# Expert blocks of 128 rows instead of 256, second-layer weights resident, attention rows loaded as they come

## The chip, the cores and the metric

The kernel runs on one core of a Trainium2 chip. The core has five engines with instruction streams of their own: TensorE (PE, matmuls, its weight loads listed as PEld), VectorE (DVE), ScalarE (ACT), GpSimd (POOL) and SyncE (SP, which here only issues transfers), and 16 DMA engines. They wait for one another through semaphores. SBUF is the on-chip memory of 128 partitions, PSUM the memory that matmuls write. The metric is the device time of one execution in microseconds (us): 2957.8 for the kernel before, the median of 3 runs (2953.08 to 2962.84).

## The reference

Input x is 4096 tokens of 256 features. It is normalised over the features, and the result goes both to attention (16 heads of 16) and to a mixture of 8 experts, of which each token uses the one with the highest score.

```
xn  = layernorm(x)
qkv = xn @ Wqkv + bqkv                      # q, k, v: 16 heads x 16 each
att = softmax(q k^T / sqrt(16)) v           # 4096 x 4096 scores for each head
a   = att @ Wout + bout
e   = argmax(xn @ wr + br)                  # one expert of 8 for each token
h   = gelu(xn @ w1[e] + b1[e])              # 256 -> 1024
y   = h @ w2[e] + b2[e]                     # 1024 -> 256
out = x + a + y
```

All inputs are float32.

## The kernel before

The instructions of each engine are written out in the order in which they run; loops (`Fori`) are loops on the chip, and every wait is explicit. `sp`, `pe`, `act`, `dve` and `pool` are the five engines.

**Attention.** A unit is one head and 512 queries: 128 units, software-pipelined in `step(i, t)`, unit s = 2 i + t, some 19 us each. For each unit TensorE computes scores twice (for the row maxima, L538, and transposed for the exponentials, L529), VectorE takes the maxima (L853), ScalarE the exponentials (L733), TensorE multiplies by the values (L556). The results of a unit are copied to `pv_sb`; SP spreads them over the partitions (`load_sums`, 8 DMAs, L375), POOL adds the parts and divides by the sums of the exponentials (`scale`, L1033 to L1039), and SP stores them to DRAM (`store_rows`, L382). The units of head 15, 120 to 127, end the loop; with each of them the rows of 512 tokens are complete for all heads.

**Projection.** `load_rows(b)` (L428) loads the rows of 512 tokens from DRAM into `oT`, two DMAs of 256 KB each; `project(n)` (L621) multiplies a tile of 128 tokens by `Wout`, two matmuls of 256 columns; VectorE adds it to x (L935), and SP stores the sums to DRAM in five pieces (L449), the last when all 32 tiles are added.

**Experts.** The tokens are sorted by expert (early in the attention loop) into blocks of RB = 256 slots. Each expert's last block is padded, so there are S / RB + 7 = 23 blocks, and `block_expert` holds the expert of each. For block b:
- POOL gathers the normalised rows of its tokens by an indirect DMA for each 128 rows (`gather`, L1072), two blocks ahead, and the sums of its tokens (`gather_sums`, L1079); it scatters the result to the output (`scatter`, L1087);
- TensorE transposes the rows (`turn_block`, L634; VectorE copies them, L929), one block ahead, then computes the hidden layer (`hidden`, L645: 8 slices of 128 features x 2 halves of the inputs; weights `w1_sb` stationary, the block's RB columns moving; ScalarE applies bias and gelu, L753) and the output (`output`, L656: for each 128 rows 8 matmuls, `hT` stationary and 256 columns of `w2_sb` moving);
- VectorE adds the bias (L944) and the sums (L948);
- SP loads both weight matrices of the expert (1 MB each) and two biases (`load_expert`, L431 to L436) two blocks ahead, into two buffers each, when the block in the buffer has been copied (`y_copied`). It first loads the expert's number from `block_expert` into a register.

On TensorE the order is: transposes of block 0, projection, then for each block b hidden(b), transposes of b + 1, output(b). On POOL: gather 0, gather 1, the last two `scale`, a wait for all five stores of sums, `gather_sums` 0 and 1, then for each b gather(b + 2), scatter(b), gather_sums(b + 2).

SBUF is shared out again: `w1_sb` and `w2_sb` lie in the values of the attention (`v_all`, 32 KB a partition), `hT` and `y_sb` in `big` (32 KB), the gathered rows in `keys`.

Of the kernel before, what the change touches and what calls it, by code (L numbers as in the profile page):

```python
# [11 lines left out]
P = 128  # L12
# [42 lines left out]
RB = 256  # L55
# [26 lines left out]
def build(nc, x, w_qk, w_vr, b_qk, b_vr, w_out, b_out, w1, b1, w2, b2,  # L82
          c_ident, c_identh, c_before, c_ones, c_heads, c_shift, c_route, c_tokens, out):
    ctx = ExitStack()
    with ctx:
# [21 lines left out]
        big = sb("big", [P, KH * S])  # L107
# [3 lines left out]
        v_all = sb("v_all", [P, H, KT, D])  # L111


        v_flat = v_all[:, :, :, :].rearrange("p h k d -> p (h k d)")
        w1_sb = v_flat[:, 0:2 * KH * F].rearrange("p (b k f) -> p b k f", b=2, k=KH)
        w2_sb = v_flat[:, 2 * KH * F:2 * KH * F + 2 * FT * E].rearrange("p (b f e) -> p b f e", b=2, f=FT)
        hT = big[:, 0:2 * FT * RB].rearrange("p (b f r) -> p b f r", b=2, f=FT)
        at = 2 * FT * RB
        y_sb = big[:, at:at + 2 * RT * E].rearrange("p (b r e) -> p b r e", b=2, r=RT)
        sums_g = wide[:, 0:GBUFS * RT, :].rearrange("p (b r) e -> p b r e", b=GBUFS)  # L120
        b1_all = sb("b1_all", [P, N_EXPERTS * FT])
# [29 lines left out]
        rows_g = keys[:, 0, :].bitcast(F32).rearrange("p (b r e) -> p b r e", b=GBUFS, r=RT)  # L151
        xgT = v_unit[:, 0, :, :].rearrange("p k c -> p (k c)").rearrange("p (b k r) -> p b k r", b=2, k=KH)
# [12 lines left out]
        wvr_sb = sb("wvr_sb", [P, KH, E + N_EXPERTS])  # L165
        wout_sb = sb("wout_sb", [P, KH, E])
# [99 lines left out]
        w_ready = [sem(f"w_ready{n}") for n in range(2)]  # L266
# [17 lines left out]
        W_BLOCK = 4 * DMA  # L284
# [8 lines left out]
        def _(sp):  # L293
# [124 lines left out]
            step(62, 0)  # L418
            step(62, 1, ahead=False)
            step(63, 0, ahead=False)  # L420
            store_rows(UNITS - 2)
            load_sums(UNITS - 1, 0)
            store_rows(UNITS - 1)

# [6 lines left out]
            def load_expert(b, t):  # L431
                e = sp.value_load(block_expert[0:1, bass.ds(b, 1)], min_val=0, max_val=N_EXPERTS - 1)
                sp.dma_start(w1_sb[:, t, :, :], w1[bass.ds(e, 1), :, :, :].rearrange("x p k f -> (x p) k f")).then_inc(w_ready[t], 16)
# [29 lines left out]
        def _(pe):  # L463
# [691 lines left out]
```

## Time and profile before

| | us |
|---|---|
| median of 3 runs | 2957.8 |
| profiled execution | 2957.92 |
| its span, first to last instruction | 2956.1 |
| TensorE busy (matmuls) | 2855.2 (97%) |
| VectorE busy | 2511.7 (85%) |
| ScalarE busy | 2384.3 (81%) |
| POOL busy | 1102.1 (37%) |
| attention: last values on TensorE | about 2575 |
| experts: first to last matmul | 2618.7 to 2947.1 |

The busy times are of the whole span. The last 380 us are another kernel, as it were: VectorE and ScalarE are busy in 1 to 3 tenths there, TensorE in 9, and the DMA engines in 5 to 6 where the attention needs 2 to 3. Times in the rows further down are microseconds from the span's start. PE rows are records of the profiler; a matmul with float32 operands leaves two of them, and the duration of one is longer than the distance to the next, since they are pipelined. "[idle before <- releaser]" is how long the engine had done nothing before a row, and what it waited for.

### The profile page before, as it was taken

Reading aid. Unit: us, or ns where it says so; the run is one execution under the profiler, and the core shown is the slowest. Engines: PE = TensorE matmul, PEld = TensorE weight load, DVE = VectorE, ACT = ScalarE, POOL = GpSimd, SP = SyncE. Lnnn points to the kernel's source line nnn. Section 1 sums busy time; section 2 is a strip of 40 time slices with the busy share of each in tenths; the row PEclk is TensorE's granted clock in tenths of the full one; section 3 lists DMA queues with packets and bytes.
Section 4 is the critical chain, followed back from the end, with each engine's and each line's share of the span. In section 5 each row is a group of like instructions: output and inputs, shape, how many; then the busy total and the mean of one; then the engine's idle time right before and its main releaser. Section 6 shows DMA issues by size and latency. Waiting matters only on the chain.

```text
span 2956.1 us, 102026 instructions
## 1 busy us (share of the span) xinstructions
PE 2855.2 (97%) x26610; PEld 1132.3 (38%) x26610; DVE 2511.7 (85%) x2472; ACT 2384.3 (81%) x4562; POOL 1102.1 (37%) x2872
## 2 busy tenths in 40 slices
PE   6989999999999999999999999999999999899998
PEld 3423333333333333333333333333333333288887
DVE  6689999999999999999999999999999999321111
ACT  5469999999999999999999999999999999712221
POOL 1114444444444444444333333333333333334443
PEclk9979999999999999999999999999999999999999
DMA  7413333333332323333322322222223233265564
GB/s 226 119 34 65 64 64 64 63 63 63 63 63 61 61 62 61 64 64 64 64 64 63 63 63 63 64 61 61 61 62 64 64 64 64 72 232 201 204 208 144
DMA packets 315806, 250.84 MB, mean 85 GB/s; under 512 B 250097, under 2 KB 291319, under 8 KB 297591
## 3 DMA queue, kind: packets, MB, share of 16 engines
q1 hardware_dynamic: 308122, 234.10, 32.8%
q0 software_dynamic: 7648, 16.29, 1.8%
q8 instruction: 19, 0.31, 0.0%
q14 instruction: 17, 0.14, 0.0%
HBM read 186.77 MB, written 31.24 MB: 74 GB/s over the span
## 4 chain that ended last, share of the span: by engine, by line
PE 93%; DVE 3%; issue 2%; DMA 1%; ACT 0%; SPq 0%; POOL 0%; ACTq 0%; POOLq 0%; DVEq 0%
PE pv L556 38%; PE st L529 37%; PE ring L645 5%; PE st L656 5%; PE ring L538 3%; PE ring L498 2%; DVE chunk_max L853 2%; PE ring L621 1%; PE st L470 0%; DVE stats L793 0%; DMA b_sb<-b 0%; PE st L634 0%; DMA wide<-o_rows 0%; ACT big L733 0%; PE ring L481 0%
## 5 line engine op out<-in xcount | busy, mean ns | idle before, releaser
L853 DVE TENSOR_REDUCE chunk_max<-ring 128x1 f32<-128x1024 f32 x2048 | 2377.6, 1218 | 44.5 <-PE ring L538 28.3
L733 ACT ACTIVATE big<-st 128x512 f32<-128x512 f32 x4096 | 2184.2, 599 | 194.6 <-PE st L529 123.2
L556 PE MATMUL pv<-big,v_unit 128*32 128x256 f32 x16384 | 1286.6, 391 | 31.9 <-ACT pv_sb L726 31.6
L529 PE MATMUL st<-queries,keys 51*128 51x512 f16 x4096 | 1269.6, 382 | 12.4 <-issue 10.9
L538 PE MATMUL ring<-keys,queries 48*128 48x512 f16 x4096 | 1267.9, 383 | 5.8 <-DVE chunk_max L853 5.7
L529 PEld LDWEIGHTS st<-queries,keys 51*128 51x128 f16 x4096 | 333.4, 93 | 994.8 <-issue 886.5
L556 PEld LDWEIGHTS pv<-big,v_unit 128*32 128x32 f32 x16384 | 339.9, 108 | 618.7 <-issue 607.3
L1033 POOL TENSOR_TENSOR o_pairs<-o_in 128x256 f32<-128x256 f32 x128 | 93.4, 730 | 782.0 <-DMA o_in<-pv_sb 782.0
L538 PEld LDWEIGHTS ring<-keys,queries 48*128 48x128 f16 x4096 | 341.6, 93 | 67.3 <-issue 57.9
L753 ACT ACTIVATE big<-ring,b_sb 128x256 f32<-128x256 f32 x184 | 77.1, 471 | 241.8 <-PE ring L645 241.7
L990 POOL TENSOR_TENSOR v_unit<-v_all,bvr_sb 128x512 f32 (+1 forms) x128 | 162.6, 1270 | 49.4 <-issue 33.5
L645 PE MATMUL ring<-v_unit,v_all 128*128 128x256 f32 x736 | 162.8, 379 | 0.9 <-DVE x_sb L935 0.5
L656 PE MATMUL st<-v_all,big 128*128 128x256 f32 x736 | 162.7, 379 | 0.0
L929 DVE COPY v_unit<-st 128x512 f32<-128x512 f32 x23 | 15.9, 692 | 166.8 <-PE st L634 166.8
L1027 POOL TENSOR_TENSOR inv_sum<-inv_rest,inv_sum 128x64 f32<-128x64 f32 x384 | 123.0, 320 | 70.4 <-POOL inv_rest L1025 70.4
L1023 POOL TENSOR_TENSOR inv_rest<-o_sum,inv_sum 128x64 f32<-128x64 f32 x384 | 122.7, 320 | 69.1 <-POOL inv_sum L1027 45.7
L645 PEld LDWEIGHTS ring<-v_unit,v_all 128*128 128x128 f32 x736 | 139.7, 190 | 20.6 <-DVE x_sb L935 0.9
L656 PEld LDWEIGHTS st<-v_all,big 128*128 128x128 f32 x736 | 138.1, 190 | 17.9
L944 DVE TENSOR_TENSOR big<-st,b_sb 128x512 f32<-128x512 f32 x23 | 15.9, 692 | 148.2 <-PE st L656 148.2
L1025 POOL TENSOR_SCALAR inv_rest<-inv_rest 128x64 f32<-128x64 f32 x384 | 93.3, 243 | 74.9 <-POOL inv_rest L1023 74.9
L1020 POOL TENSOR_SCALAR inv_sum<-o_sum 128x64 int32<-128x64 int32 x128 | 31.1, 243 | 205.8 <-DMA o_rows<-o_out 205.0
L1087 POOL DMA_INDIRECT out<-big,block_tokens x46 | 46.5, 1011 | 155.5 <-DVE big L948 146.7
(102 smaller groups left out, 957.5 us busy)
## 6 DMA issues: line engine op xcount, KB each, us to landing
keys<-k_parts SPq DMA_DIRECT2D x256, 256.0 KB
v_all<-w SPq DMA_DIRECT2D x46, 1024.0 KB, 6.7
keys<-k_parts SPq DMA_DIRECT2D x256, 128.0 KB
o_in<-pv_sb SPq DMA_DIRECT2D x1024, 32.0 KB
queries<-max_parts SPq DMA_DIRECT2D x384, 1.0 KB
x_sb<-x SPq DMA_DIRECT2D x4, 1024.0 KB, 9.5
xn_rows<-wide SPq DMA_DIRECT2D x4, 1024.0 KB, 4.5
q_parts<-wide SPq DMA_DIRECT2D x16, 256.0 KB, 2.7
```

Of the source, the lines that this page charges most:

```text
L529: nc.tensor.matmul(st[:, j % STBUFS, :], keys[LOW:LOW_END, t, j * P:(j + 1) * P], queries[LOW:LOW_END, t, :], start=True, stop=True).then_ ...
L538: ins = nc.tensor.matmul(ring[:, c % 2, half, :], queries[0:SPLIT_ROWS, t, qt * P:(qt + 1) * P], keys[0:SPLIT_ROWS, t, kc * KCHUNK + half ...
L556: last = nc.tensor.matmul(pv[c:c + VCOL, lo:hi], v_unit[:, t, j, :], probs[:, j % PBUFS, lo:hi], start=(j < 4 and lo == 0), stop=(j >= KT ...
L645: last = nc.tensor.matmul(bank(f // 2)[:, (f % 2) * RB:(f % 2 + 1) * RB], w1_sb[:, t, k, f * P:(f + 1) * P], xgT[:, t, k, :], start=(k == ...
L656: last = nc.tensor.matmul(st[:, 1 + t, r * E:(r + 1) * E], hT[:, t, f, r * P:(r + 1) * P], w2_sb[:, t, f, :], start=(f == 0), stop=(f == F ...
L733: nc.scalar.activation(probs[:, j % PBUFS, :], st[:, j % STBUFS, :], ACT.Exp, scale=0.25).then_inc(st_taken, 1)
L853: nc.vector.tensor_reduce(chunk_max[:, t, c // NKC, c % NKC:c % NKC + 1], ring[:, c % 2, :, :].rearrange("p a b -> p (a b)"), axis=X_AXIS, ...
L990: nc.gpsimd.tensor_tensor(v_unit[:, to, :, 0:D], v_all[:, bass.ds(head, 1), :, :].rearrange("p h k d -> p (h k) d"), bvr_sb[:, bass.ds(hea ...
L1023: nc.gpsimd.tensor_tensor(inv_rest[:, :], total, inv_sum[:, :], ALU.mult).then_inc(inv_ready, 1)
L1025: nc.gpsimd.tensor_scalar(inv_rest[:, :], inv_rest[:, :], -1.0, 2.0, ALU.mult, ALU.add).then_inc(inv_ready, 1)
L1027: nc.gpsimd.tensor_tensor(inv_sum[:, :], inv_rest[:, :], inv_sum[:, :], ALU.mult).then_inc(inv_ready, 1)
L1033: nc.gpsimd.tensor_tensor(o_pairs[:, :, :, :], o_in[:, :, 0:2, :], o_in[:, :, 2:4, :], ALU.add).then_inc(pairs_summed, 1)
```

## The change

- RB is 128: 39 blocks of 128 slots. The hidden layer's matmuls have 128 moving columns instead of 256; the output is 8 matmuls a block instead of 16, of the same shape; each gather, sum and scatter is one indirect DMA a block.
- The second-layer weights of all 8 experts lie in SBUF (64 KB a partition, in the place of `v_all` and `big`, now one tensor `main`). Experts 0 to 3 are loaded once the values have been read for the last time, experts 4 to 7 at the end of the attention, ahead of the stores of sums in SP's queue. `output` picks its expert by a register, which TensorE loads from `block_expert` between `hidden` and the next block's transposes. Output 0 waits for all eight.
- SP loads only the first-layer weights for each block (when the hidden layer two blocks before is done) and the biases (when that block's bias has been added).
- `load_rows(b)` is issued as units end, between the last steps of SP; the last sums of the attention are no longer behind the loads of rows and of an expert's four transfers.
- `w1_sb` moves to `keys`, `hT` to `v_unit`, the gathered rows and their transposes to `wqk_sb` and `wvr_sb`, `y_sb` to `wide`.

```diff
-RB = 256
+RB = 128
...
-        big = sb("big", [P, KH * S])
+        main = sb("main", [P, H * KT * D + KH * S])
+        big = main[:, H * KT * D:]
...
+        w2_all = main[:, :].rearrange("p (n f e) -> p n f e", n=N_EXPERTS, f=FT)
...
+            def load_w1(b, t):
+                e = expert_of(b)
+                sp.dma_start(w1_sb[:, t, :, :], w1[bass.ds(e, 1), :, :, :].rearrange("x p k f -> (x p) k f")).then_inc(w1_loaded[t], 16)
+
+            def load_biases(b, t):
+                e = expert_of(b)
+                sp.dma_start(b1_sb[:, t, :], b1_all[:, bass.ds(e * FT, FT)]).then_inc(biases_loaded[t], 16)
+                sp.dma_start(b2_sb[:, t, :], b2[bass.ds(e, 1), :].rearrange("x e -> (x e)").partition_broadcast(P)).then_inc(biases_loaded[t], 16)
+
+            def load_w2(lo, hi):
+                for e in range(lo, hi):
+                    sp.dma_start(w2_all[:, e, :, :], w2[e, :, :, :]).then_inc(w2_loaded, 16)
+
             step(62, 0)
             step(62, 1, ahead=False)
+            for b in range(3):
+                load_rows(b)
             step(63, 0, ahead=False)
-            store_rows(UNITS - 2)
-            load_sums(UNITS - 1, 0)
-            store_rows(UNITS - 1)
...
+            load_rows(3)
             sp.wait_ge(v_unit_ready, UNITS)
-            load_expert(0, 0)
-            for b in range(NQB - 1):
-                load_rows(b)
+            load_w2(0, N_EXPERTS // 2)
+            store_rows(UNITS - 2)
+            load_rows(4)
+            load_sums(UNITS - 1, 0)
+            load_rows(5)
+            store_rows(UNITS - 1)
+            load_w1(0, 0)
             load_sums(UNITS, 1)
-            load_expert(1, 1)
+            load_rows(6)
+            load_w1(1, 1)
+            for t in range(2):
+                load_biases(t, t)
             store_rows(UNITS)
             load_rows(NQB - 1)
+            load_w2(N_EXPERTS // 2, N_EXPERTS)
 
             for lo, hi in SUM_STORES:
...
             def expert_step(b, t):
-                wait_alone(sp, y_copied, b + 1, sp_turns)
-                load_expert(b + 2, t)
+                wait_alone(sp, h_ready, (FT // 2) * (b + 1), sp_turns)
+                load_w1(b + 2, t)
+                wait_alone(sp, y_biased, b + 1, sp_turns)
+                load_biases(b + 2, t)
...
-                wait(pe, w_ready[t], W_BLOCK * (i + 1))
+                wait(pe, w1_loaded[t], DMA * (i + 1))
...
                         last = nc.tensor.matmul(st[:, 1 + t, r * E:(r + 1) * E], hT[:, t, f, r * P:(r + 1) * P],
-                                                w2_sb[:, t, f, :], start=(f == 0), stop=(f == FT - 1))
+                                                w2_all[:, bass.ds(e, 1), f, :].rearrange("p n e -> p (n e)"), start=(f == 0), stop=(f == FT - 1))
...
                 hidden(b, t, GBUFS // 2 * i + u // 2)
+                e = pe.value_load(block_expert[0:1, bass.ds(b, 1)], min_val=0, max_val=N_EXPERTS - 1)
                 if ahead:
                     turn_block(i, u + 1)
-                output(b, t)
+                if isinstance(b, int) and b == 0:
+                    pe.wait_ge(w2_loaded, N_EXPERTS * DMA)
+                output(b, t, e)
```

The order of TensorE in one of the first blocks, before: hidden layer, transposes of the next block, output (MATMUL rows are instructions here, not the profiler's records; `v_all` holds both weight matrices, `v_unit` the transposed rows, `big` the hidden activations).

```order
L645 MATMUL ring<-v_unit,v_all 128x256 x16
L634 MATMUL st<-ident,keys 128x128 x4
L656 MATMUL st<-v_all,big 128x256 x16
L645 MATMUL ring<-v_unit,v_all 128x256 x16
L634 MATMUL st<-ident,keys 128x128 x4
```

And the same place now (`keys` holds the first-layer weights, `main` those of the second layer, ISA rows are register instructions).

```order
L665 MATMUL ring<-wvr_sb,keys 128x128 x16
L683 TENSOR_LOAD block_expert
L683 ISA x2
L654 MATMUL st<-ident,wqk_sb 128x128 x2
L676 ISA
L676 MATMUL st<-main,v_unit 128x256
L676 ISA
L676 MATMUL st<-main,v_unit 128x256
```

The hidden layer keeps 16 matmuls with half the columns, the output has 8 instead of 16, each behind a register instruction, and a register is loaded from SBUF in between.

SP's queue at the end of the attention before, from the last store but two of rows on (`o_rows<-o_out` is `store_rows`, `o_in<-pv_sb` is `load_sums`, `wide<-o_rows` is `load_rows`, `v_all<-w` a weight matrix).

```order
L382 DMA o_rows<-o_out 16x8x64
L432 TENSOR_LOAD block_expert
L432 ISA x2
L433 ISA
L433 DMA v_all<-w 128x2048
L434 DMA v_all<-w 128x2048
L435 ISA
L435 DMA b_sb<-b_all 128x8
L436 ISA
L436 DMA b_sb<-b 128x256
L428 DMA wide<-o_rows 128x512 x14
L375 DMA o_in<-pv_sb 128x1x64 x8
```

And now, from the load of rows 7 on (`main<-w` are second-layer weights, `sum_rows<-x_sb` the stores of sums).

```order
L384 DMA o_rows<-o_out 16x8x64
L423 DMA wide<-o_rows 128x512 x2
L440 DMA main<-w 128x2048 x4
L467 DMA sum_rows<-x_sb 128x8x256 x3
L467 DMA sum_rows<-x_sb 128x6x256
L467 DMA sum_rows<-x_sb 128x2x256
```

The 14 transfers of rows that stood ahead of the last load of sums have moved to before and behind it, and four weight matrices stand ahead of the stores of sums.

## Rows read from the trace of the kernel before

**Rows 1.** The page, costliest groups: line engine op, count | busy us, mean ns | idle before

```profile
L753 ACT ACTIVATE big<-ring,b_sb 128x256 f32<-128x256 f32 x184 | 77.1, 471 | 241.8 <-PE ring L645 241.7
...
L656 PE MATMUL st<-v_all,big 128*128 128x256 f32 x736 | 162.7, 379 | 0.0
```

**Rows 2.** The chain of waits from 2570: start us, length us, what.

```profile
2578.91 8.80 DMA wide<-o_rows
2587.76 30.43 PE ring L621 x128
2618.69 7.17 PE ring L645 x32
...
2947.11 0.70 DVE big L944
```

**Rows 3.** Timeline of one block: start us, us, engine, line, operation [idle before <- releaser].

```profile
2740.16 7.07 PE L656 MATMUL st<-v_all,big 128*128 128x256 f32 x32
...
2747.06 7.07 PE L645 MATMUL ring<-v_unit,v_all 128*128 128x256 f32 x32
...
2748.24 0.69 DVE L948 TENSOR_TENSOR big<-big,wide 128x512 f32<-128x512 f32 x1 [0.29 <-DVE big L944]
...
2749.84 0.34 SPq L433 DMA_DIRECT2D v_all<-w  x1
2749.85 1.02 POOL L1087 DMA_INDIRECT out<-big,block_tokens  x1 [6.04 <-DVE big L948]
...
2752.48 0.98 POOL L1079 DMA_INDIRECT wide<-sum_rows,block_tokens  x1 [0.30 <-issue]
...
2753.97 0.60 PE L634 MATMUL st<-ident,keys 128*128 128x128 f32 x4
...
2754.41 2.76 PE L656 MATMUL st<-v_all,big 128*128 128x256 f32 x12
...
2754.74 0.20 POOL L1069 COPY block_tokens<-slot_tok 128x2 int32 x1
2755.72 0.97 POOL L1072 DMA_INDIRECT keys<-xn_rows,block_tokens  x1 [0.79 <-POOL block_tokens L1069]
```

**Rows 4.** The column sums' weight loads: count, ns min/median/max, first and last start.

```profile
L488 PEld LDWEIGHTS pv<-ones,v_all x16: 190/192/192, 33.4 to 35.0; 128*128 128x128 f32 x16
```

**Rows 5.** The register loads of SP, line L432, same columns.

```profile
L432 SPq TENSOR_LOAD <-block_expert x23: 263/268/742, 2574.8 to 2920.7; - x23
```

**Rows 6.** DMA issues, KB each, us to landing; landing of the gathers, L1072.

```profile
v_all<-w SPq DMA_DIRECT2D x46, 1024.0 KB, 6.7
...
DMA to landing us min/median/max: 2.9/3.8/6.2
```

**Rows 7.** Timeline at the end of the attention and of the projection.

```profile
2560.43 5.11 SPq L375 DMA_DIRECT2D o_in<-pv_sb  x8
...
2567.28 0.73 POOL L1033 TENSOR_TENSOR o_pairs<-o_in 128x256 f32<-128x256 f32 x1 [3.79 <-DMA o_in<-pv_sb]
...
2575.16 0.60 ACT L726 ACTIVATE pv_sb<-pv 128x512 f32<-128x512 f32 x1 [1.46 <-PE pv L556]
...
2587.45 5.17 SPq L375 DMA_DIRECT2D o_in<-pv_sb  x8
...
2598.17 0.72 POOL L1033 TENSOR_TENSOR o_pairs<-o_in 128x256 f32<-128x256 f32 x1 [24.16 <-DMA o_in<-pv_sb]
...
2604.97 0.62 SPq L382 DMA_DIRECT2D o_rows<-o_out  x1
...
2606.91 1.62 SPq L428 DMA_DIRECT2D wide<-o_rows  x2
...
2623.57 1.00 POOL L1079 DMA_INDIRECT wide<-sum_rows,block_tokens  x1 [18.70 <-DMA sum_rows<-x_sb]
```

**Rows 8.** Windows: us, busy of PE, PEld, DVE, ACT, POOL, clock, DMA share, GB/s.

```profile
2587.00:2592.00 5.00, 4.25 (x10) 3.44 (x11) 0.85 (x2) 0.00 (x0) 0.00 (x0) 0.50 1.06 399
...
2610.00:2615.00 5.00, 5.00 (x25) 4.38 (x24) 2.37 (x6) 0.00 (x0) 0.00 (x0) 1.00 1.04 361
```

More of the change, by code:

```diff
@@ L265, in build @@
         slot_tok_loaded = sem("slot_tok_loaded")
-        w_ready = [sem(f"w_ready{n}") for n in range(2)]
+        w1_loaded = [sem(f"w1_loaded{n}") for n in range(2)]
+        w2_loaded = sem("w2_loaded")
+        biases_loaded = [sem(f"biases_loaded{n}") for n in range(2)]
         gather_ready = sem("gather_ready")
@@ L283, in build @@
         W_LOADS = 14
-        W_BLOCK = 4 * DMA
+        BIASES = 2 * DMA
         A_LOADS = 4 * DMA
@@ new lines, in load_w2 @@
+            def load_w2(lo, hi):
+                for e in range(lo, hi):
+                    sp.dma_start(w2_all[:, e, :, :], w2[e, :, :, :]).then_inc(w2_loaded, 16)
+            step(62, 0)
+            step(62, 1, ahead=False)
+            for b in range(3):
+                load_rows(b)
+            step(63, 0, ahead=False)
+            load_rows(3)
+            sp.wait_ge(v_unit_ready, UNITS)
+            load_w2(0, N_EXPERTS // 2)
+            store_rows(UNITS - 2)
+            load_rows(4)
@@ L648, in hidden, with output @@
                         last.then_inc(h_ready, 1)
-            def output(b, t):
+            def output(b, t, e):
                 wait(pe, y_copied, b - 1)
@@ L747, in expert_step @@
                 b = 2 * i + t
-                wait(act, w_ready[t], W_BLOCK * (i + 1))
+                wait(act, biases_loaded[t], BIASES * (i + 1))
                 wait(act, y_ready, b - 1)
@@ L925, in turned @@
                 wait(dve, xgT_ready, b + 1)
-                if isinstance(b, int) and b == 0:
-                    wait(dve, pv_done, NBATCH * (UNITS - 1))
                 wait(dve, h_ready, (FT // 2) * (b - 1))
-                nc.vector.tensor_copy(xgT[:, t, :, :].rearrange("p k r -> p (k r)"), st[:, 0, :]).then_inc(xgT_copied, 1)
+                nc.vector.tensor_copy(xgT[:, t, :, :].rearrange("p k r -> p (k r)"), st[:, 0, 0:KH * RB]).then_inc(xgT_copied, 1)
             turned(0, 0)
@@ L941, in expert_step @@
                 wait(dve, y_stored[t], RT * DMA * i)
-                wait(dve, w_ready[t], W_BLOCK * (i + 1))
+                wait(dve, biases_loaded[t], BIASES * (i + 1))
                 wait(dve, y_ready, b + 1)
-                nc.vector.tensor_tensor(y_sb[:, t, :, :], st[:, 1 + t, :].rearrange("p (r e) -> p r e", r=RT),
+                nc.vector.tensor_tensor(y_sb[:, t, :, :], st[:, 1 + t, 0:RT * E].rearrange("p (r e) -> p r e", r=RT),
                                         b2_sb[:, t, :].unsqueeze(1).to_broadcast([P, RT, E]), ALU.add).then_inc(y_biased, 1)
```

28 lines of the change are left out of this document (10 added, 18 removed).

## The prediction

> **What bounds the kernel now.** I read the busy line of the page first, which stands in the table above: TensorE is busy 97% of the span (2855 of 2956 us). Then the chain of waits over the last 380 us: the attention ends at 2575, then for 12.7 us nothing runs on TensorE but one block's transposes, because the projection waits for rows of the attention (8.80 us of it a DMA); the projection of 32 tiles is one TensorE piece of 30.43 us; from 2618.69 to 2947 only expert matmuls stand in the chain, pieces of L645 and of L656 in turn, the first of 7.17 us [rows 2]. So the stretch that the change touches is bound by TensorE, except for the 12 us hole and the tail. The attention loop before it (87% of the time) keeps its instructions; I give it no gain and no loss.
>
> **Expert blocks, TensorE.** In the timeline of one block 32 matmul records of L656 start at 2740.16 and those of L645 at 2747.06: 6.90 us for 32 records, 0.216 us for each record of 256 columns, with a weight load of 128x128 for each. The four transposes start at 2753.97, L656 again at 2754.41: 0.11 us for a record of 128 columns, also with a load of its own [rows 3]. A matmul in f32 is two records (x736 for 368). A block is therefore 6.9 + 0.44 + 6.9 = 14.25 us, and 23 of them, with a first one that is some microseconds longer, make the 328.4 us from 2618.69 to 2947.1.
> After: 4096/128 + 7 = 39 blocks. Hidden layer: 8 x 2 matmuls = 32 records as before, now with 128 columns; output: 8 matmuls = 16 records of 256 columns; 2 transposes. What a record of an ordinary f32 matmul with 128 columns costs does not stand in the trace. From below it is 0.11 (the transposes). From the weight load's side: 16 loads of the same size, for matmuls of 1 column, start from 33.4 to 35.0, 15 steps in 1.6 us, 0.107 each [rows 4]. If loads run beside the matmul before them, as they must at 0.216 for 256 columns, the record is the larger of the two, 0.11. If a load could not hide, it would be 0.107 + 0.11 = 0.216. I take 0.11: the transposes show both side by side. Block: 32 x 0.11 + 2 x 0.11 + 16 x 0.216 = 7.2 us; 39 make 281 against 328 now.
>
> A rule speaks against this. The trace has 0.11 us for load plus 128 columns in the transposes [rows 3]. The Trainium skill (TensorE: Matmul & The Clock Gate, Part 3, "The mechanism") says that a weight load overlaps matmuls in flight only when its row group differs; here all loads fill the whole array. By the rule the hidden layer would keep its 6.9 us per block; the trace disagrees already at 256 columns, where 0.216 holds a load and 256 columns.
>
> **The register on TensorE.** Each block adds one load of a register (TENSOR_LOAD, 0.263 to 0.742 us on SP [rows 5], and two register instructions) and a register instruction ahead of each of 8 output matmuls. Now such instructions already stand between the matmuls of L656 in the loop, and L656 shows 0.0 us of idle time in front of 736 records [rows 1]: they run ahead of the array. Below: 0. Above: if the array ran empty at each load, about what SP takes from release to issue at its own, 0.9 us (y_copied at 2748.93, DMA issue at 2749.84 [rows 3]), times 39 = 35 us. I take 0, the nearer row being TensorE's own.
>
> **The other engines per block of 7.2 us.** ScalarE: 8 activations at 0.47 us each for 256 elements [rows 1] are under 3.8 us, and they will have half the elements. VectorE: a copy and two additions, each with half the elements of the 0.69 us now [rows 3], some 1.3 us. POOL: it now has three indirect DMAs of about 1.3 us a block and a copy with 1.0 us to the next DMA, 5 us. Its chain is the tight one: y_copied at 2748.93, scatter issued 0.9 us later, 1.3 us to the sums, 1.3 to the copy of indices, 1.0 to the gather [rows 3]: the gather for block b+3 is issued some 5.7 us after the end of block b, and its transposes stand 7.2 + 3.5 = 10.7 us after it. It may take 4.9 us to land; it takes 2.9 / 3.8 / 6.2 (min, median, max) [rows 6]. So it hides, with 1 us to spare. First-layer weights (1 MB, 6.7 us in pairs now [rows 6]) are asked for at the end of hidden layer b, 10 us before use; biases 2.5 us after the end of block b, 5.7 us before use. Bytes per microsecond hardly change: one block of 256 now moves 2 MB of weights in 14.25 us, the new ones 1 MB in 7.2. Net of these: 0, above 0.6 us a block.
>
> **Rows of the attention.** Rows 0 to 5 are loaded during the last two units and while SP waits; row 6 follows the last load of sums. SP issues six more DMAs before step(63,0), some 3 us in all, and what it issues behind them is for a unit that starts a unit later (18 us), so the attention feels nothing; at worst it loses those 3 us once. The last load of sums is asked for at 2576.1 instead of 2587.45: the copy that it needs ended at 2575.76, and one register load and one weight load (0.9 + 0.4) stand ahead. It takes 5.17 us to issue, 1.7 to land (issued until 2565.54, used at 2567.28 a unit earlier), then POOL needs 6.8 us (2598.17 to 2604.97, when its rows are stored), then 1.9 us for that store to land (2606.91) [rows 7]: row 7 is asked for at 2591.8 instead of 2606.91 and is there by 2597. The projection runs from 2575.7 without a hole (the block's transposes come first). Its pace at the full clock is 0.864 us a tile (128 records x 0.216 = 27.7 us); now it begins at 2587.76 with the granted clock at 0.5, the lower level of 1.2 GHz, up to 2592 [rows 8], which is why it takes 30.4. It ends at 2603.4 and hidden layer 0 starts at 2604.2 instead of 2618.69: 14.5 us.
>
> **What is late next.** SP's queue has four more loads of 1 MB (experts 4 to 7) ahead of the five stores of sums. Now from the request of row 7 (2606.91) to POOL's first gather of sums (2623.57) pass 16.7 us, for 4.5 MB [rows 7]; the queue moves 361 to 399 GB/s when full [rows 8], and I take 370. 4.2 MB more are 11.3 us: 2591.8 + 16.7 + 11.3 = 2619.8. The four weight loads are there at about 2608, when output 0 wants them. But POOL issues the gather of block 2 only behind that wait and behind two gathers of sums: 2.6 + 1.0 us more, then 3 us to land, 2626.4. TensorE wants it after hidden layer 1: 2604.2 + 7.2 + 3.5 = 2615. It stands still for 11.4 us. Today the same gather is hidden, since a block lasts 14.25 us. After the hole of 12 us now the clock stays at half for some 4 to 5 us of work [rows 8]; the same again costs 2.4 us.
>
> **The sum.** 2626.4 + rest of block 1 (0.2 + 3.5) + 2.4 for the clock + 37 blocks x 7.2 = 266.4: TensorE ends at 2899. The tail is now 2956.1 - 2947.1 = 9.0; one scatter less (1.3) and shorter VectorE work (0.5) make it 7.2: span 2906. The profiled execution takes 2957.9 for a span of 2956.1, so 1.8 more: 2908 us, against 2957.9 profiled and 2957.8 median. The blocks give 48 less, the hole 14.5 less, the new hole takes 14 back.
>
> **Rivals.**
> - Weight loads bind at 128 columns (slower). Place: the hidden layer's 32 records. At 0.216 a record a block costs 32 x 0.106 = 3.4 us more, 38 blocks 129 us: 3037. With the 190 ns that one load shows as its duration [rows 4] it is 2.6 us a block, 3005. Decides from 0.15 us a record on. For it: loads are 190 ns long. Against it: their starts are 0.107 apart and the transposes run at 0.11. Chance 0.07. The skill's overlap rule above is this rival.
> - The register load empties the array: up to 35 us, 2943, with half of it 2925. For it: no row of TensorE shows a TENSOR_LOAD. Against it: idle time 0.0 before L656. Chance 0.12. The Trainium skill (DMA: Bandwidth & Descriptors, "Latency and other measured facts") puts a floor of about 600 ns under a tensor_load, where SP's rows have 268; by it the sum would be 2931 if nothing hid it.
> - The gather chain binds each block: at a landing of 6.2 us the period is (9.5 + 6.2)/2 = 7.8, 37 x 0.6 = 22 us more, 2930. For it: the weight load now falls into the same microseconds. Against it: median 3.8. Chance 0.14.
> - No new hole, as sums land earlier than the queue's rate lets me think: 2908 - 13.8 = 2894. Against it: the full rate of the rows. Chance 0.07.
> - The smaller blocks give nothing since the padding grows: excluded by the count, 39 x 128 = 4992 rows against 23 x 256 = 5888.
>
> **How the numbers follow.** Forecast 2908, chance 0.6 (own range 2900 to 2918). The range takes in the case without the hole and both of the waits per block: 2892 to 2944. A measurement of this kernel tells 0.3%, 9 us, from no change: faster is below 2949. Forecast, gather chain, no hole and nine tenths of the register case are faster, 0.91, less 0.03 for what I have not seen; same 0.04; slower 0.08.
>
> **What would show it.** Records of the hidden layer 0.11 us apart; no idle time on TensorE in front of the output matmuls behind the register load; the projection starting at 2575 to 2576 at full clock; one hole of about 11 us in front of the transposes of block 2, ended by the gather, with POOL waiting for the stores of sums until 2620; blocks 7.2 us apart after it. Hidden records at 0.15 or more, or a gap in every block, make it wrong.

## The result, and the profile after

The changed kernel takes 2921.8 us (median of 4 runs, 2920.6 to 2932.2), the kernel before 2956.5 in the same comparison: ratio 0.989, interval [0.987, 0.991]. The forecast was 2908 in a range of 2892 to 2944. Direction and range held; the forecast itself was 14 us too low, more than the 9 us that a measurement tells, and the narrower range of the mechanism itself (2900 to 2918) was missed by 4 us. The profiled execution is the slowest of the four: 2932.2 us for a span of 2930.4.

TensorE's waits from the end of the attention on, in the changed kernel's own view (line waited for <- releaser: us in total, times, longest):

```profile
PE st L654 <- DMA wqk_sb<-xn_rows,block_tokens: 18.4, 7, 9.7
PE st L676 <- DMA main<-w: 4.6, 1, 4.6
PE ring L641 <- DMA wide<-o_rows: 1.3, 1, 1.3
```

L654 are the transposes of gathered rows, L676 the output, L641 the projection. The forecast had one hole of 11.4 us in the first line and nothing in the others. The first line's seven waits are one of 9.7 and six small ones.

The page's section 5 (xcount | busy us, mean ns | idle before), the two groups that answer to [rows 1]:

```profile
L676 PE MATMUL st<-main,v_unit 128*128 x624 | 146.7, 390 | 4.6 <-DMA main<-w 4.6
...
L665 PE MATMUL ring<-wvr_sb,keys 128*128 128x128 f32 x1248 | 145.7, 275 | 0.5 <-DVE x_sb L957 0.5
```

In front of the hidden layer's 1248 records (L665) TensorE stands for 0.5 us in all, and in front of the output, which now stands behind a register load in each of 39 blocks, only once, for the weights.

The chain of waits through that place (start us, length us, what), to be held against [rows 2]:

```profile
2600.63 2.75 DMA o_rows<-o_out
2603.40 0.35 SPq L423
2603.79 3.32 DMA wide<-o_rows
2607.15 3.73 PE ring L641 x16
...
2623.31 7.46 DMA sum_rows<-x_sb
...
2631.55 0.35 POOL wide L1101
...
2634.80 3.62 DMA wqk_sb<-xn_rows,block_tokens
2638.46 0.69 PE st L654 x2
2639.15 5.61 PE st L676 x16
2644.76 3.57 PE ring L665 x32
2648.33 0.22 PE st L654 x2
2648.55 3.47 PE st L676 x16
...
2657.39 7.24 DMA wqk_sb<-xn_rows,block_tokens
2664.68 0.44 PE st L654 x2
2665.11 3.48 PE st L676 x16
```

One reads from top to bottom: the last row store, the request for the last eighth of rows (L423), its landing; then the last store of sums, POOL's first gather of sums (L1101), the gather of block 2, its transposes. From 2644.76 on the chain runs at TensorE's pace, 3.57 + 0.22 + 3.46 = 7.25 us a block, 3.57 / 32 = 0.112 us for a hidden record. And at 2657.39 a gather stands in the chain again, with 7.24 us, in the middle of the blocks. The output behind the hole takes 5.61 instead of 3.46.

The granted clock and the transfers in stretches (us; busy us of PE, PEld, DVE, ACT, POOL; clock; DMA share; GB/s):

```profile
2558.00:2574.00 16.00, 15.41 (x141) 4.10 (x140) 0.00 (x0) 15.13 (x30) 5.57 (x15) 1.00 0.98 362
...
2581.00:2606.00 25.00, 24.82 (x118) 21.37 (x114) 12.03 (x29) 0.60 (x1) 6.32 (x20) 1.00 0.51 145
2606.00:2611.00 5.00, 3.72 (x16) 2.96 (x16) 1.64 (x5) 0.00 (x0) 0.00 (x0) 1.00 1.00 389
...
2638.00:2643.00 5.00, 4.54 (x12) 3.73 (x13) 0.42 (x1) 0.00 (x0) 3.08 (x4) 0.50 0.16 52
```

The projection (2581.5 to 2610.9, its first 25 us in the second row) runs at 2.4 GHz, where before it began at half of that [rows 8]. The DMA engines are full twice: at 2558 to 2574, before the attention's end, with the second-layer weights of experts 0 to 3, and from 2606 on. At 2638, after 9.7 us in which TensorE stood, the clock is at its lower level, 1.2 GHz.

To compare executions, distances are taken from the attention's end E (last record of the values), since what lies before E varies by some microseconds and has nothing to do with the change. "Again" is a second profiled execution of the same kernel (experiment 12, the last below).

| from E, us | forecast | after | again |
|---|---|---|---|
| E itself | 2575.7 | 2581.3 | 2576.7 |
| last load of sums, first issue | 0.4 | 5.7 | 5.8 |
| rows 7 asked for | 16.1 | 22.1 | 21.4 |
| POOL's first gather of sums | 44.1 | 50.3 | 49.1 |
| transposes of block 2 | 50.7 | 57.2 | 56.0 |
| TensorE ends | 323.3 | 343.8 | 338.9 |
| span ends | 330.5 | 349.1 | 344.3 |

The kernel before has TensorE's end at E + 371.9. So two terms of the forecast are off: 5 to 6 us arise before rows 7 are asked for and are only passed on from there, and 10 to 14 us (10.3 in the second execution, 14.0 in the first) arise between the transposes of block 2 and TensorE's end.

### The profile page after: what moved, and what is told of

It reads as the page before. It is cut to its first block, busy times and chain, and to the rows that moved or that the text cites. A ratio compares the mean times of both kernels' runs of the same rounds, so it can differ in the third digit from the quotient of the medians.

```text
span 2930.4 us, 104281 instructions
## 1 busy us (share of the span) xinstructions
PE 2819.1 (96%) x26996; PEld 1117.2 (38%) x26997; DVE 2515.6 (86%) x2520; ACT 2405.8 (82%) x4690; POOL 1085.0 (37%) x2867
## 4 chain that ended last, share of the span: by engine, by line
PE 90%; DVE 3%; DMA 3%; issue 2%; SPq 1%; POOL 1%; ACT 0%; POOLq 0%; DVEq 0%; ACTq 0%
PE pv L576 39%; PE st L549 37%; PE st L676 4%; PE ring L558 3%; PE ring L665 3%; PE ring L518 2%; DVE chunk_max L877 2%; DMA wqk_sb<-xn_rows,block_tokens 2%; SPq L467 0%; DVE stats L817 0%; PE ring L501 0%; PE st L654 0%; SPq L377 0%; DMA o_in<-pv_sb 0%; DMA sum_rows<-x_sb 0%
## 5 line engine op out<-in xcount | busy, mean ns | idle before, releaser
L757 ACT ACTIVATE main<-st 128x512 f32<-128x512 f32 x4096 | 2184.6, 599 | 194.9 <-PE st L549 125.8
L576 PE MATMUL pv<-main,v_unit 128*32 128x256 f32 x16384 | 1286.9, 392 | 32.1 <-ACT pv_sb L750 31.6
L549 PE MATMUL st<-queries,keys 51*128 51x512 f16 x4096 | 1269.1, 382 | 12.4 <-issue 11.2
L576 PEld LDWEIGHTS pv<-main,v_unit 128*32 128x32 f32 x16384 | 339.9, 108 | 619.4 <-issue 609.3
L777 ACT ACTIVATE v_unit<-ring,b_sb 128x128 f32<-128x128 f32 x312 | 97.4, 365 | 210.9 <-PE ring L665 210.7
L1012 POOL TENSOR_TENSOR v_unit<-main,bvr_sb 128x512 f32 (+1 forms) x128 | 162.7, 1271 | 49.4 <-issue 33.5
L676 PE MATMUL st<-main,v_unit 128*128 x624 | 146.7, 390 | 4.6 <-DMA main<-w 4.6
L665 PEld LDWEIGHTS ring<-wvr_sb,keys 128*128 128x128 f32 x1248 | 145.4, 192 | 2.9 <-DVE x_sb L957 0.9
L951 DVE COPY wvr_sb<-st 128x256 f32<-128x256 f32 x39 | 16.6, 425 | 151.3 <-PE st L654 151.3
L665 PE MATMUL ring<-wvr_sb,keys 128*128 128x128 f32 x1248 | 145.7, 275 | 0.5 <-DVE x_sb L957 0.5
L676 PEld LDWEIGHTS st<-main,v_unit 128*128 128x128 f32 x624 | 119.4, 197 | 20.4 <-issue 4.8
L1109 POOL DMA_INDIRECT out<-wide,block_tokens x39 | 39.6, 1016 | 134.5 <-DVE wide L970 129.0
```

The costliest lines, as they stand in the source:

```text
L549: nc.tensor.matmul(st[:, j % STBUFS, :], keys[LOW:LOW_END, t, j * P:(j + 1) * P], queries[LOW:LOW_END, t, :], start=True, stop=True).then_ ...
L576: last = nc.tensor.matmul(pv[c:c + VCOL, lo:hi], v_unit[:, t, j, :], probs[:, j % PBUFS, lo:hi], start=(j < 4 and lo == 0), stop=(j >= KT ...
L665: last = nc.tensor.matmul(bank(f // 2)[:, (f % 2) * RB:(f % 2 + 1) * RB], w1_sb[:, t, k, f * P:(f + 1) * P], xgT[:, t, k, :], start=(k == ...
L676: last = nc.tensor.matmul(st[:, 1 + t, r * E:(r + 1) * E], hT[:, t, f, r * P:(r + 1) * P], w2_all[:, bass.ds(e, 1), f, :].rearrange("p n e ...
L757: nc.scalar.activation(probs[:, j % PBUFS, :], st[:, j % STBUFS, :], ACT.Exp, scale=0.25).then_inc(st_taken, 1)
L777: ins = nc.scalar.activation(hT[:, t, f, :], bank(f // 2)[:, (f % 2) * RB:(f % 2 + 1) * RB], ACT.Gelu, bias=b1_sb[:, t, f:f + 1])
```

## The experiments

Each was run beside the kernel before on the same chip; the ratio is to that. Distances from E are of the profiled execution.

**1. Which half of the change gains?** Blocks of 128 rows alone in the kernel before:

```diff
-RB = 256
+RB = 128
```

(The rest of the edit only cuts views of buffers to the smaller size.)

> The kernel before with blocks of 128 rows and nothing else: both weight matrices are loaded for each block, 2 MB of weights in what would be 7.2 us of TensorE. Theory A (TensorE bound, the transfers just fit: 2.6 MB a block at 370 GB/s are 7.1 us): blocks 7.2 to 7.6 us apart, 2956 - 45 + 4 = about 2912 to 2925, as much gain as the whole change. Rival (transfers bind once both matrices are loaded for each block, by the 8 us from issue to landing and contention with the gathers): blocks 9 us or more apart, 39 x 9 = 351 against 328 before, 2975 or more, and TensorE waits for weights in each block.

Measured: 3019.2 us, ratio 1.020 [1.015, 1.026]. TensorE's waits in it:

```profile
PE ring L645 <- DMA b_sb<-b: 64.3, 16, 5.4
```

and the timeline of one of the 16 (start, us, engine, line, operation [idle before <- releaser]):

```profile
2800.70 0.33 SPq L433 DMA_DIRECT2D v_all<-w  x1
...
2801.13 0.38 SPq L434 DMA_DIRECT2D v_all<-w  x1
...
2802.36 0.78 SPq L436 DMA_DIRECT2D b_sb<-b  x1
2802.41 5.28 PEld L645 LDWEIGHTS ring<-v_unit,v_all 128*128 128x128 f32 x32 [4.29 <-DMA b_sb<-b]
...
2811.18 3.76 PEld L645 LDWEIGHTS ring<-v_unit,v_all 128*128 128x128 f32 x32
```

With both weight matrices loaded per block, behind the block's last addition, the bias that is issued last of four transfers lands too late for every second block. The hole costs twice: 4 us of standing, and 5.28 us instead of 3.76 for the hidden layer's loads behind it. So the rival holds: blocks some 10 us apart and 3019 for its "2975 or more". The mean was 258 GB/s between 2700 and 2900, below the 362 to 389 of full stretches, so the likely limit is the chain from y_copied to the last landing (2 MB within one short block) and not the mean rate. No run separates the two.

**2. All of the change but the block size** (RB stays 256; the gathered rows get memory of their own, the hidden activations lie in `wide`):

```diff
-RB = 128
+RB = 256
```

> The changed kernel with blocks of 256 rows as before (gathered rows in memory of their own, hidden activations in the part of the big input tile that is free by then); all else of the change stays. Theory A (the block size carries the gain in the expert phase, the rest only moves the projection ahead by 13 us and gives most of it back through the queue): the blocks stay 14.25 us apart (output matmuls as many as before), 2945 to 2952. Rival (resident weights and relieved transfers are what made the expert phase shorter): expert phase at least 20 us shorter than before, 2925 or less.

Measured: 2955.8 us, ratio 1.000 [0.997, 1.003], above the 2945 to 2952 that was expected. TensorE's waits:

```profile
PE st L654 <- DMA rows_g<-xn_rows,block_tokens: 8.2, 1, 8.2
PE ring L641 <- DMA wide<-o_rows: 2.2, 1, 2.2
PE st L676 <- DMA main<-w: 1.4, 1, 1.4
```

The projection ends 12.4 us earlier against E than before, and the new waits behind it (8.2 and 1.4 us) and the slow stretch behind the longer one (2.4 us) give 12.0 back: TensorE ends at E + 371.3 against 371.9. So alone the small blocks lose 2.0% and the rest gains nothing; together they gain 1.1%. What the rest of the change does is to let small blocks pay. Which part of it does that is not shown: the weights are resident, so half the bytes move for each block, and the first-layer load is also asked for at the end of the hidden layer instead of behind the last addition. Small blocks with that earlier request alone were not run.

**3. The gather of block 2 ahead of POOL's wait for the sums.**

```diff
+            gather(2, 2, 1)
             pool.wait_ge(sum_stored, len(SUM_STORES) * 16)
```

> The changed kernel with the gather of block 2 issued by POOL ahead of its wait for the stores of sums; nothing else moves. Theory A (what binds is the landing of the stores of sums, and all of POOL's work per block stands behind it): the 9.7 us hole in front of the transposes of block 2 goes, but scatter 0 and with it the gather of block 3 still wait for the sums of block 0, so a hole of about 9 us opens in front of the transposes of block 3; 2920 to 2923 us, no more than 2 us gained. Theory B (the gather of block 2 in its place is the whole cost, as the prediction had it): the hole goes and TensorE keeps its pace; 12 us less (9.7 and the half clock behind it), 2910.

Measured: 2919.8 us (2915.7 to 2924.7), ratio 0.986 [0.981, 0.992], not to be told from the change itself. The hole moved by half a block:

```profile
PE st L654 <- DMA wqk_sb<-xn_rows,block_tokens: 10.3, 9, 2.2
PE ring L665 <- DVE wvr_sb L951: 8.3, 1, 8.3
```

It now stands in front of hidden layer 2 and is ended by VectorE's copy of the transposes (L951), which in VectorE's order is behind the addition of block 0's sums. Theory A had the amount, 8.3 us for "about 9", and the place half a block too late. What binds is the wait for the stores of sums, through whichever engine comes first.

**4. Experts 4 to 7 behind the stores of sums.**

```diff
-            load_w2(N_EXPERTS // 2, N_EXPERTS)
             for lo, hi in SUM_STORES:
...
+            load_w2(N_EXPERTS // 2, N_EXPERTS)
```

> The changed kernel with the loads of second-layer weights 4 to 7 issued behind the five stores of sums; TensorE waits for the first four before output 0 and for all eight ahead of block 4 (enough for these inputs, whose blocks 0 to 3 belong to experts 0 to 3). Theory A (the queue: 4 MB stand ahead of the stores): the wait of 4.6 us before output 0 goes, POOL's wait for the stores ends 11 to 13 us earlier, the hole of block 2 shrinks from 9.7 to about 2; 12 to 15 us less than the changed kernel, 2907 to 2910. Rival (the stores of sums land when they do for another reason, the projection's end or HBM writes): POOL's wait ends within 3 us of where it does now, and only the 4.6 us go, 2917.

(TensorE waits for four experts before output 0 and for all before block 4, which is enough for these inputs.) Measured: 2915.1 us, ratio 0.986 [0.980, 0.991]. POOL's first gather of sums comes at E + 38.3 instead of 50.3, the 12 us of 4.2 MB that the forecast's rate of 370 GB/s gives (11.3); the wait for weights is gone; the hole of block 2 is 5.9 us. The hole was expected to shrink to 2 us. It stays larger since the gather of block 2 now lands beside the moved 4 MB, in 6.22 us instead of 3.62:

```profile
2616.04 6.22 DMA wqk_sb<-xn_rows,block_tokens
```

The interval of the ratio overlaps that of the change. TensorE ends at E + 333.1 against 343.8 and 338.9 in the two executions of the changed kernel, so the trace shows a gain and the ratio does not yet.

**5. What are the small holes? Gathers three blocks ahead instead of two.**

```diff
+            gather(2, 2, 1)
+            gather(3, 3, 1)
             pool.wait_ge(sum_stored, len(SUM_STORES) * 16)
...
-                    gather(GBUFS * i + u + 2, ...)
+                    gather(GBUFS * i + u + 3, ...)
```

> POOL issues the gathers of blocks 2 and 3 before its wait for the stores of sums, and in every later step the gather of block b+3 instead of b+2. Theory A (the six small holes of 1 to 2 us in front of transposes are the gather's chain: issued 5.7 us after the end of the block before, it lands in 4 to 6.4 us at these blocks): a gather that is issued 7.2 us earlier has time to spare, all six go, some 8 us. The hole of block 2 is not gone but stands in front of hidden layer 2, as with gather 2 alone moved, since VectorE's copy of the transposes is behind the sum of block 0: 8 us. Against gather 2 alone moved (2919.8) that gives 2912. Theory B (these gathers land late because the transfers' queues are full then, whenever they are issued): the holes stay, 2919 to 2921.

Measured: 2907.4 us (2906.6 to 2909.6), ratio 0.983 [0.981, 0.985]: below the change's interval. All of TensorE's waits behind the attention that are longer than 0.5 us:

```profile
PE ring L665 <- DVE wvr_sb L951: 5.5, 1, 5.5
PE st L676 <- DMA main<-w: 3.9, 1, 3.9
PE ring L641 <- DMA wide<-o_rows: 1.2, 1, 1.2
```

No wait for a gather is left. TensorE ends at E + 326.9. Theory A holds, and its gain was larger than the 8 us put down for it.

**6. What makes those gathers late? First-layer loads an eighth as large from block 2 on.**

```diff
-  sp.dma_start(w1_sb[:, t, :, :], w1[bass.ds(e, 1), :, :, :]...)
+  sp.dma_start(w1_sb[:, t, 0, 0:F // 4], w1[bass.ds(e, 1), :, 0, 0:F // 4]...)
```

> Leaves out seven eighths of each first-layer weight load from block 2 on (128 KB in place of 1 MB, so the hidden layers from block 2 on are not the reference's); nothing else changes. Theory C (the late gathers are late because the 1 MB load, issued 0.9 us ahead of the gather, fills the DMA engines): every gather lands in about 3 us, the six small holes go, the hole of block 2 stays at 9 to 10 us: 2913. Theory D (some blocks' gathers are slow by their own, by the rows that they fetch): the holes stay at the same blocks with landings of 4 to 6 us, 2920 to 2922.

Measured: 2914.1 us (three of the four between 2912.7 and 2914.6, one 2937.8), ratio 0.988 [0.984, 0.992], which overlaps that of the change; TensorE ends at E + 328.9 against 343.8 and 338.9. The waits for gathers, and the gathers' landing:

```profile
PE st L657 <- DMA wqk_sb<-xn_rows,block_tokens: 8.7, 1, 8.7
...
DMA to landing us min/median/max: 2.6/2.8/6.7
```

The one of 8.7 is block 2's; the six small ones are gone, with every gather at the same rows as before. So the 1 MB load beside it, issued 0.9 us ahead of each gather, makes it late, not the rows that a block fetches (Theory D falls). Blocks 7, 31, 36 and 38 are hit in both executions of the changed kernel and the other two differ (5 and 18, then 9 and 14); why these, and not others with the same load beside them, stays open.

**7. Experiments 4 and 5 together.** 

> Gathers three ahead, as in the run before, and the second-layer weights of experts 4 to 7 behind the five stores of sums, as in the third experiment of the first set (TensorE waits for four of the eight before output 0, for all before block 4). If the two holes have separate causes, they add: with the weights behind, 2915.1, the hole of 5.9 us in front of block 2's transposes goes since its gather was issued 35 us earlier and the sums are there at once, and the small holes (some 7 us) go: 2902 to 2903. Rival: the 4 MB that then move beside the first blocks delay the first gathers of sums, and the copy of block 2's transposes behind them: 2907 to 2910. If it comes out at 2912 or more, the holes were not what the weights' place and the gathers' lead decide.

Measured: 2910.5 us (2906.9 to 2913.2), ratio 0.984 [0.983, 0.986]: no better than the gathers alone. The sum of the two gains does not come; the time is the rival's (2907 to 2910) within its spread, the cause is another. The waits:

```profile
PE ring L665 <- issue: 7.7, 1, 7.7
PE ring L641 <- DMA wide<-o_rows: 2.0, 1, 2.0
```

The gathers' holes and the wait for weights are gone, and hidden layer 2 waits 7.7 us at 2622 for something that the view does not name. The rival's cause, VectorE's copy of block 2's transposes, is done at 2621.9, before TensorE would use it. The candidate was its first-layer weights: in SP's queue they now stand behind the four matrices. The next run tests that.

**8. The four matrices behind first-layer weights,** two by two.

```diff
+            expert_step(0, 0)
+            load_w2(4, 6)
+            expert_step(1, 1)
+            load_w2(6, 8)
```

> Gathers three ahead; the second-layer weights of experts 4 to 7 no longer directly behind the stores of sums but two by two behind the first-layer weights of blocks 2 and 3 in SP's queue (TensorE waits for four before output 0, for all eight before block 4, which is enough for these inputs). Theory F: the 7.7 us hole in front of hidden layer 2 in the run before with both changes is the wait for the first-layer weights of block 2, issued at 2613.9 behind the 4 MB that landed at 2626.5. Then it goes: the attention ends at 2575, the projection at 2605, 39 blocks of 7.24 us and 0.5 for the first make TensorE's end 2888, span 2894, 2896 us. Rival 1: 2 MB beside each of blocks 1 and 2 make other transfers late (first-layer weights of block 3 or 4, or a gather of sums): a hole of 3 to 5 us, 2899 to 2901. Rival 2: the hole was not the weights' but VectorE's copy behind the sums of block 0: it stays, 2903 or more.

Measured: 2902.4 us (three between 2896.9 and 2902.5, one 2929.3), ratio 0.984 [0.978, 0.989].

```profile
PE ring L668 <- issue: 2.1, 1, 2.1
PE st L657 <- DMA wqk_sb<-xn_rows,block_tokens: 1.9, 2, 1.3
```

The 7.7 us are gone, so Theory F holds in its cause; TensorE ends at E + 318.9 against 323.1 in experiment 7. Of the forecast, 2896, it misses 6 us: Rival 1's smaller waits are there, now in front of hidden layer 3.

**9. One matrix a block.** 

> As the run with the second-layer weights behind the first-layer weights, but one expert's weights behind each of the biases of blocks 2 to 5 in SP's queue instead of two behind each of two, and TensorE waits for all eight before block 8 (enough for these inputs). Theory: the two holes left in that run (2.05 us in front of hidden layer 3, whose 1 MB was issued at 2618.0 behind 2 MB and landed at 2630.1; 1.3 us in front of a block's transposes) are the remainder of that queue, and go when the 4 MB are spread: TensorE's end 3 us earlier, 2899 us against 2902. Rival: the 4 MB fill the DMA engines for as long as they last wherever they stand, and the same 3 us turn up one or two blocks later: 2902.

Measured: 2900.9 us (2895.5 to 2906.9, 6 runs), ratio 0.980 [0.977, 0.984]. TensorE ends at E + 318.1, 0.8 us better than in experiment 8; gathers are waited for 3.0 us instead, the longest 2.0. That is nearer the rival, by which the 4 MB fill the engines wherever they stand; the time alone (2900.9 for 2899 or 2902) does not decide. This is the best version run, 21 us under the changed kernel. Its interval does not overlap that of the change, but it does overlap that of experiment 5, so what lies beyond the gathers' lead is not shown by the times, only by the distances from E (318 against 327, of one execution each, where two of the changed kernel differ by 4.9).

**10. Are the 5.7 us before the last load of sums the work of experts 0 to 3?** Their loads left out.

```diff
-            load_w2(0, N_EXPERTS // 2)
```

> Leaves out the loads of second-layer weights of experts 0 to 3, which stand ahead of the last but one load of sums (blocks of these experts then use what is in that memory). Theory E (these 4 MB, in flight from 2558 to 2573, hold up the loads of sums of unit 127, the stores of its rows and all behind it): the loads of sums land within 3 us of their issue, the last eighth of rows is asked for some 17 us after the attention's end instead of 22, POOL's first gather of sums comes 45 us after it instead of 50, and the hole of block 2 shrinks from 9.7 to about 5: 2916 to 2917. Rival (POOL's scale and SP's own issuing set this, the transfers only run beside them): row 7 still 21 to 22 us after the end, 2921 to 2922.

Measured: 2920.9 us (2917.2 to 2927.0), ratio 0.987 [0.985, 0.989]. In its trace the stretch ahead of the attention's end, and SP at its end:

```profile
2558.00:2574.00 16.00, 15.41 (x141) 4.12 (x140) 0.00 (x0) 15.13 (x30) 6.20 (x16) 1.00 0.46 114
...
2566.58 5.12 SPq L377 DMA_DIRECT2D o_in<-pv_sb  x8
2580.18 0.61 SPq L384 DMA_DIRECT2D o_rows<-o_out  x1
```

and of the changed kernel (both have E at 2581.3), the first two lines from its chain of waits:

```profile
2571.21 5.96 DMA o_in<-pv_sb
2577.34 0.74 POOL o_pairs L1055
...
2584.15 0.61 SPq L384 DMA_DIRECT2D o_rows<-o_out  x1
2586.47 0.36 SPq L431 DMA_DIRECT2D keys<-w  x1
2587.03 5.13 SPq L377 DMA_DIRECT2D o_in<-pv_sb  x8
```

The DMA share falls from 0.98 to 0.46, POOL starts on unit 127's sums at 2573.4 instead of 2577.3, the store of its rows is issued at 2580.18 instead of 2584.15, rows 7 are asked for at E + 17.4 instead of 22.1, and POOL's first gather of sums comes at E + 46.2 instead of 50.3. Theory E holds for the chain. It is wrong on the hole, which stays at 10.0 us: with its rows there in time and less of a wait for weights (2.2 us), TensorE arrives earlier by as much. The medians (2920.9 and 2921.8) do not show the 4 us; they are within the spread of either. Nor does TensorE's end, E + 338.6, against the 338.9 of the changed kernel's second execution: the 4 MB delay the chain, but what that costs the whole kernel is not shown.

**11. The register load.** Four in place of one.

```diff
                 e = pe.value_load(block_expert[0:1, bass.ds(b, 1)], ...)
+                e = pe.value_load(block_expert[0:1, bass.ds(b, 1)], ...)   # and twice more
```

> Four loads of block_expert into TensorE's register per block instead of one, all between the hidden layer and the next transposes. Theory G (TensorE's sequencer is ahead of its array, and a load of 0.3 us with its two register instructions stays inside that lead): the time does not change, 2919 to 2924. Rival: the lead is used up by one load, and each further one is paid, 0.6 us (0.3 for the load, 0.3 for the register instructions): 1.8 us a block, 39 blocks 70 us, 2990. Between them: the lead covers two or three loads, and some tenths of a microsecond show in front of the transposes in every block: 2930 to 2950.

Measured: 2954.9 us (10 runs), ratio 0.999 [0.998, 1.000]; the unaltered kernel beside it 2925.4. The waits of L654, and one place:

```profile
PE st L654 <- issue: 26.9, 34, 2.1
...
2695.85 0.41 PE L654 MATMUL st<-ident,wqk_sb 128*128 128x128 f32 x2 [0.71 <-issue]
```

and one of the four lines, as the changed kernel's single one:

```profile
L684 PEldq TENSOR_LOAD <-block_expert x39: 296/302/489, 2611.1 to 2944.8; - x39
```

The case between the two theories: a load itself is 0.30 us; three more cost 29.6 / 39 = 0.76 us a block, not the 1.8 of the rival, and in nearly every block TensorE stands for some 0.8 us in front of the transposes with no releaser named. This fits a lead of the sequencer that hides one load and does not cover four; the lead itself stands in no row. How much room one load leaves was not measured with two.

**12. The changed kernel again.** 

> The changed kernel, unaltered, for a second profiled execution. Theory H (the 6.2 us that its first profile is late by before unit 0 are of that execution and not of the change): unit 0 starts at 146 to 148 us instead of 151.6 and the attention ends at 2574 to 2576, with all later distances as before: span 2919 to 2921. Rival (it is of the change): unit 0 again at 151 to 152, span 2926 to 2930.

Measured: 2925.4 us (2922.8 to 2929.4), ratio 0.990 [0.988, 0.992]. The two executions part in the first 45 us; windows of this execution, then of the first one:

```profile
35.00:40.00 5.00, 5.00 (x38) 4.28 (x38) 1.13 (x8) 3.62 (x8) 0.00 (x0) 1.00 0.76 247
```

```profile
35.00:40.00 5.00, 5.00 (x25) 5.00 (x25) 0.56 (x3) 1.18 (x3) 0.00 (x0) 0.50 0.78 254
```

In the first execution the granted clock was 0.50 there, 1.2 GHz, in the setup, and so it was in experiment 10; in this one, in the kernel before and in all other experiments it was 1.00. The first values follow at 156.5 instead of 161.4 and E at 2576.7 instead of 2581.3, 4.6 us, and the same kernel does both: Theory H holds. But the setup does not fix E. Experiment 5 has this window:

```profile
35.00:40.00 5.00, 5.00 (x25) 5.00 (x26) 0.51 (x3) 1.20 (x2) 0.00 (x0) 1.00 0.76 250
```

TensorE is as slow there as in the first execution (25 records in 5 us), with a granted clock of 1.00; its first values come at 160.7, and E at 2575.5. Why the setup is slow in some executions, and what moves E by as much in the attention, stays open. The distances behind E are in the table above.

## Why the forecast was right in direction and 14 us too low

- **Attention unchanged: right.** E is 2576.7 against 2575.7 in the second execution; of the first one's 5.6 us, 4.6 are not of the change, as the second execution shows (experiment 12).
- **Blocks, 7.2 us: right.** 7.25 measured; the hidden layer's records 0.112 apart for the 0.11 taken. The rival that weight loads bind is out. The Trainium skill (TensorE: Matmul & The Clock Gate, Part 3, "The mechanism") says that a weight load overlaps matmuls in flight only when its row group differs; this trace does not bear that sentence out, as 128x128 loads hide behind records of 128 columns that use the whole array. The same section of the Trainium skill also lets a load for the background weight buffer be pulled ahead, and with that the 0.112 us do not clash.
- **Register load at nothing: right at one, with less room than the working said.** "They run ahead of the array" is true up to a lead; three further loads cost 0.76 us a block. The Trainium skill (DMA: Bandwidth & Descriptors, "Latency and other measured facts") gives a floor of some 600 ns for such a load; TensorE's have a median of 303 ns in the changed kernel.
- **Projection from the attention's end: right.** It starts 0.2 us behind E, at full clock, against 12.7 us before; a wait of 1.3 us for rows 7 came on top.
- **"The last load of sums is asked for at 2576.1": wrong, by 5.3 us.** This is the first step that failed. The working put a register load and one weight load ahead of it and left out that the four loads of experts 0 to 3, issued 13 us earlier, fill the engines until 2573. The transfers of unit 127's sums, the store of its rows and with it everything behind in SP's queue are late. Experiment 10 takes the loads away and gets 4 to 5 us back at rows 7, though none at TensorE's end.
- **From rows 7 to POOL's first gather of sums, 16.7 + 11.3 = 28.0 us: right.** 28.1 measured in the first execution, 27.7 in the second. The forecast's own hole (11.4 us) came out as 9.7 with the wait of 4.6 us for weights ahead of it, the same lateness in two pieces, with a slow stretch behind it of 2.5 us for the 2.4 taken.
- **"So it hides, with 1 us to spare": wrong, by 10 us.** The second step that failed, and the larger one. The working compared 4.9 us with the landing of gathers in the kernel before and took its median (3.8, maximum 6.2 [rows 6]). With a 1 MB load 0.9 us ahead of it, some gathers take 5.6 to 7.4 us in the chain, six times in the blocks behind block 2: 10 us of delay (7 in the second execution, its other six waits being 6.3 us), and in the first 1.6 for the clock that falls once behind it. The rival "gather chain binds each block" had the mechanism and was wrong in that it binds a few. Experiments 5 and 6 show it from both sides: an earlier issue or a smaller neighbour, and the holes are gone.
- **Tail: 7.2 taken, 5.4 measured.** 1.8 us the other way.

The sum, for the first execution: 5.6 (before E) + 6.5 (to the transposes of block 2) + 14.0 (behind them: 10 gathers, 1.6 clock, 1.7 for 7.25 in place of 7.2, rest 0.7) - 1.8 (tail) = 24.3 over the forecast's span of 2906. For the second, whose time of 2922.8 is near the median: 1.0 + 5.3 + 10.3 - 1.8 = 14.8. That the range of 2892 to 2944 holds is owed to its having been drawn wide enough to take in the rivals; the forecast's own range did not hold.

## What to carry over

When a block gets shorter, the transfers that it needs do not: list for each chain what it has to land in, and compare that with the slowest landing beside the new neighbours, not with the median beside the old ones. Loads that are early "because the room is free" still fill the queues: look for small transfers issued behind them on which a chain depends, and put bulk loads behind these. And test halves of a change apart, since here neither half gained alone.

## What the hardware showed that was not expected

- Small transfers behind 4 MB: a load of sums of 32 KB lands 2.1 us after its issue as the median of all, and unit 127's eighth, issued at 2571.2, landed 6.0 us later.
- A hole on TensorE is paid twice. After 9.7 us of standing the output took 5.61 us instead of 3.46; after most of the 4 us holes of experiment 1 the hidden layer's loads took 5.3 instead of 3.8, but after the one of 3.81 us in front of 2702.47 its matmuls took 3.83, which is no loss. Small holes vary too: behind that in front of 2664.68 (1.85 us) the output took 3.48, behind that in front of 2858.22 (1.97 us) 5.05.
- One register load a block on TensorE brought no wait that the trace shows; four cost 29.6 us in 39 blocks.
- The attention's end varies between executions of kernels that share it, 2570.2 (experiment 9) to 2579.3 (experiment 11) where the setup's granted clock was 1.00, as much as several of the gains sought here. Distances from a common milestone tell such kernels apart where medians of four runs do not.
